# Attention's logits into TensorE's gaps, the low token table ahead of silu, the second shared down projection behind the expert loop

## The chip, the cores and the metric

The kernel runs on one core of one Trainium2 chip. The metric is the device time of one execution in microseconds (us), taken as the median of several runs. The engines are called TensorE (PE), VectorE (DVE), ScalarE (ACT), GpSimd (POOL) and SyncE (SP, which here only issues DMAs).

## The reference, cut to what matters

One block works on 1024 tokens (B=2 sequences, S=512) of D=256 features: an additive attention with running sums, then a mixture of 16 experts, two of them per token, beside one shared expert. Each half is normed and added to its input.

```python
x = x + _layernorm(_L0_attn_ref(_layernorm(x), ...))      # cumulative sums over the sequence
x = x + _layernorm(_L0_ffn_ref(_layernorm(x), ...))
# _L0_ffn_ref:
logits = xt @ Wr.T + bias                 # router, E = 16
probs = softmax(logits); topk_val, topk_idx = top_k(probs, 2)
w = topk_val / (sum(topk_val) + EPS)
routed = sum over the two experts of w * ((silu(xt @ Wg[e]) * (xt @ Wu[e])) @ Wd[e])
shared = (silu(xt @ sWg) * (xt @ sWu)) @ sWd
return routed + shared
```

## The kernel before, in words

All engines have an order of work written out by hand and meet at semaphores. Tokens lie in NJ=8 groups of 128 (JB=4 per sequence), features in C=2 halves of 128. PSUM has eight banks of 128x512 float32.

**Attention** works feature by token, sequence 0 before sequence 1. Its last step on VectorE is `values(b)` (line 897), which writes the attention's output into `e_feat` and counts up `a_ready`, once for each half.

**Behind the attention** TensorE runs lines 444 to 453: `att_transposed(b, pair)` (line 421) turns the attention's output to rows in PSUM, `x_transposed(b)` (line 432) turns the input x to features, which ScalarE copies into `x_feat` (`x_features`, line 641). Then come four calls of `token_logits` (line 440), two on the attention's output and two on x; each has 8 products of 16 columns, which the profile counts as 16 matmuls. The logits collect in bank 3 (`ROUTER`), and since x_transposed(0) uses banks 2 and 3, the logits wait until ScalarE has emptied them. Meanwhile VectorE takes the norm's statistics (line 906), adds the attention to x (line 911), and ScalarE sums squares of the result (line 619) and makes their root (lines 625 and 627). VectorE waits at line 974 for all four logits, then scales them (lines 975 to 982), picks the top two (lines 984 and 987), marks them (`chosen`, line 993) and leaves the differences that the gates need (lines 995 and 996).

**Routing.** TensorE runs plain matmuls whose result is not used (`keep_warm`, line 384: 9, later 5), turns the first half of the normed rows (`rows_turned(0)`, line 520; ScalarE writes these rows at line 633), and counts ranks of tokens in their expert (lines 549 to 555). VectorE makes slots from them (lines 1000 to 1012) and two one-hot tables: `tile_hot` (line 1012), from which ScalarE makes `tile_lo` (line 760) and GpSimd `tile_hi` (line 1149), and `pos_hot` (line 1018). TensorE's 16 matmuls of line 569 turn these into the token number of each slot; VectorE makes `token_of` (lines 1024 and 1025).

**The shared expert** runs between: gate and up products (`shared_half`, line 529), `shared_silu_of` (line 652, the first Silu, with a load of its table), `shared_gated` (line 918), the down products (`shared_rows`, line 538) and copies of them into `y_shared` by ScalarE (`shared_out`, line 657).

**The expert loop.** SyncE writes the normed rows to DRAM in two halves (line 307). GpSimd waits for them and for `token_of` and gathers 32 tiles of 128 tokens by indirect DMA (line 1159). 16 steps of two tiles each run on all engines: `turn` (line 467), a split into two parts (lines 699 and 923), gate and up (line 481), silu and product (lines 706 and 930), turn (line 491), down (line 502), and results to DRAM (line 312). A step p holds `gate_up(p)`, `down(p-2)`, `turn_act(p-1)` and `turn(p+2)`. Ahead of step 0 stand `turn(0)` and `turn(1)`, and in front of these line 577, where TensorE waits for all copies of the shared expert's output.

**The tail.** GpSimd gathers each token's two results (line 1168, 16 indirect DMAs); VectorE weighs them with the gates, which it makes after the loop from two exponentials (lines 780, 781, 1047 to 1051), adds `y_shared` (lines 1063 and 1071), norms and adds.

Of the kernel before, what the change touches and what calls it, by code (L numbers as in the profile page):

```python
# [22 lines left out]
ALU = mybir.AluOpType  # L23
ACT = mybir.ActivationFunctionType
# [7 lines left out]
def block_kernel(nc, x, attn_w, misc, expert_w, out):  # L32
# [27 lines left out]
    with ExitStack() as ctx:  # L60
# [47 lines left out]
        shared_act = [w_attn[:, n].rearrange("p c d -> p (c d)") for n in range(B)]  # L108
# [126 lines left out]
        XT_BANKS, XNT_BANKS = [(2, 3), (6, 7)], [(0, 1), (4, 5)]  # L235
        GATE_BANK, UP_BANK, Y_BANKS = [2, 7], [6, 0], [1, 4, 5, 6]
# [88 lines left out]
        def _(pe):  # L325
# [100 lines left out]
            def x_transposed(b):  # L426

                pe.wait_ge(a_ready, (b + 1) * C)
                for j in range(JB):
                    pe.wait_ge(x_in[2 * b + j // (JB // 2)], 16)  # L430
                    for c in range(C):
                        last = pe.transpose(bank[XT_BANKS[b][c]][:, j * P:(j + 1) * P],
                                            x_tok[:, b * JB + j, c * P:(c + 1) * P], ident[:])
                last.then_inc(xT_psum, 1)
# [8 lines left out]

            att_transposed(0, 0)
            x_transposed(0)
            att_transposed(1, 2)
            x_transposed(1)
            pe.wait_ge(xT_ready, C)
            token_logits(att_logits, e_feat, 0)
            token_logits(att_logits, e_feat, 1)  # L450
# [82 lines left out]
            def shared_rows(b):  # L533

                pe.wait_ge(shared_ready, b + 1)
                for j in range(JB):
                    dst = bank[Y_BANKS[b * JB // 2 + j // 2]][:, (j % 2) * D:(j % 2 + 1) * D]
                    last = pe.matmul(dst, shared_act[b][:, j * P:(j + 1) * P], w_down[:, E, :], start=True, stop=True)
                    if j % 2:
                        last.then_inc(shared_down, 1)  # L540
# [21 lines left out]
            shared_half(1, GATE_BANK[1], 0, shared_gate)  # L562
# [8 lines left out]
            last.then_inc(token_psum, 1)  # L571
            shared_half(1, UP_BANK[1], 1, shared_up)
            pe.wait_ge(down_in, 16)
            shared_rows(0)
            shared_rows(1)

            pe.wait_ge(shared_y, NJ // 2)
# [21 lines left out]
            routed_steps(pe, STEPS_BEFORE, step, STEPS_AFTER)  # L599


        @block.scalar
        def _(act):
# [32 lines left out]
            def x_features(b):  # L636

                act.wait_ge(v_psum, B * C)
                act.wait_ge(xT_psum, b + 1)
                for c in range(C):  # L640
                    act.activation(x_feat[:, c, b * S:(b + 1) * S], bank[XT_BANKS[b][c]][:], ACT.Copy).then_inc(xT_ready, 1)
# [104 lines left out]
            x_features(0)  # L746
            x_features(1)
            roots(ATT_NORM)
            act.wait_ge(w_lo_pool, 1 + max(n for n in range(E) if plan[n][0] >= N_OWN))
# [3 lines left out]
            normalise(0)  # L753
            xn_features(0)
            normalise(1)
            xn_features(1)
            shared_silu_of(0)
            act.wait_ge(w_lo_pool, E - N_DVE)
            act.wait_ge(tile_hot_ready, 1)
            act.activation(tile_lo, tile_hot, ACT.Copy, scale=tok_lo).then_inc(tile_lo_ready, 1)  # L760
            shared_silu_of(1)
            for n in range(NJ // 2):
                shared_out(n)
# [15 lines left out]
            act.wait_ge(logits_ready, 2)  # L779
            act.activation(exp_e, diff_e, ACT.Exp).then_inc(exp_ready, 1)  # L780
            act.activation(rs[:, 4], rs[:, 6], ACT.Exp).then_inc(exp_ready, 1)
# [11 lines left out]
        def _(v):  # L793
# [166 lines left out]
            v.wait_ge(xT_psum, B)  # L960
# [61 lines left out]
            shared_gated(0)  # L1022
# [4 lines left out]
            shared_gated(1)  # L1027

# [3 lines left out]
            v.tensor_scalar(tile_e_i[:], tile_e[0:1, 0], float(E - 1), None, ALU.min).then_inc(tile_e_ready, 1)  # L1032
            lo(FIRST)
# [12 lines left out]
            v.wait_ge(exp_ready, 2)  # L1046
            chain(v.tensor_reduce(rs[:, 5], exp_e, AX_X, ALU.add))
            chain(v.scalar_tensor_tensor(rs[:, 6], rs[:, 5], TOPK_EPS, rs[:, 4], ALU.mult, ALU.add))
            chain(v.tensor_scalar(rs[:, 7], rs[:, 6], 1.0, None, ALU.add))
            chain(v.reciprocal(gate_w[:, 0], rs[:, 7]))  # L1050
            v.tensor_tensor(gate_w[:, 1], gate_w[:, 0], rs[:, 4], ALU.mult).then_inc(gates_ready, 1)

            v.wait_ge(gates_ready, 1)
            v.wait_ge(shared_y, NJ // 2)
# [5 lines left out]
            for o, a in enumerate(OUT_GROUPS):  # L1060
                for j in range(a.start, a.stop):
                    v.wait_ge(yc_in[0][j], 16)
                    v.scalar_tensor_tensor(total[:, j], y_choice[0][:, j], gate_w[:, 0, j:j + 1], y_shared[:, j],
# [145 lines left out]
```

## Time and profile before

| | us |
|---|---|
| median of 3 runs | 170.52 (169.11, 170.52, 170.73) |
| the profiled execution, its own time | 170.46 |
| its span, first to last instruction | 168.7 |
| TensorE busy | 127.2 (75%) |
| VectorE busy | 98.9 (59%) |
| GpSimd busy | 84.9 (50%) |
| ScalarE busy | 79.3 (47%) |

The busy times are averages over a kernel whose parts have different limits; they don't say what sets the end. For that one follows the chain of waits back from the last instruction, and reads each engine's timeline around the places that the change touches. Start times count from the span's start.

### The profile page before, as it was taken

Reading aid. Unit: us, or ns where it says so; the run is one execution under the profiler, and the core shown is the slowest. Engines: PE = TensorE matmul, PEld = TensorE weight load, DVE = VectorE, ACT = ScalarE, POOL = GpSimd, SP = SyncE. Lnnn points to the kernel's source line nnn. Section 1 sums busy time; section 2 is a strip of 40 time slices with the busy share of each in tenths; the row PEclk is TensorE's granted clock in tenths of the full one; section 3 lists DMA queues with packets and bytes.
Section 4 is the critical chain, followed back from the end, with each engine's and each line's share of the span. In section 5 each row is a group of like instructions: output and inputs, shape, how many; then the busy total and the mean of one; then the engine's idle time right before and its main releaser. Section 6 shows DMA issues by size and latency. Waiting matters only on the chain.

```text
span 168.7 us, 2431 instructions
## 1 busy us (share of the span) xinstructions
PE 127.2 (75%) x671; PEld 90.6 (54%) x672; DVE 98.9 (59%) x258; ACT 79.3 (47%) x166; POOL 84.9 (50%) x96
## 2 busy tenths in 40 slices
PE   4899999999969999978898999999999800000000
PEld 1376444434459976535568999998998600000000
DVE  1866585999998829653433535535444321568763
ACT  3064947774833736662534455465455450022141
POOL 7203694999790000032777777777200007777750
PEclk9999999999999655999999999999999985555555
DMA  4992535079800002310343466679986252336313
GB/s 143 300 390 107 186 96 157 14 211 309 299 9 0 6 0 79 106 64 0 93 98 111 109 181 205 173 171 108 130 134 231 93 170 73 114 93 181 99 54 133
DMA packets 15242, 22.05 MB, mean 131 GB/s; under 512 B 1664, under 2 KB 11008, under 8 KB 15232
## 3 DMA queue, kind: packets, MB, share of 16 engines
q1 hardware_dynamic: 12928, 15.63, 28.1%
q0 software_dynamic: 2304, 6.29, 18.4%
q8 instruction: 5, 0.08, 0.2%
q14 instruction: 5, 0.04, 0.1%
HBM read 15.63 MB, written 6.29 MB: 130 GB/s over the span
## 4 chain that ended last, share of the span: by engine, by line
PE 58%; POOL 12%; DVE 12%; DMA 7%; issue 6%; ACT 3%; SPq 0%; DVEq 0%; POOLq 0%
PE bank L481 12%; PE bank L344 10%; PE bank L502 8%; PE bank L440 6%; POOL h_feat L1168 5%; POOL m_feat L1168 4%; PE bank L467 4%; POOL s_feat L1159 3%; DVE p_feat L890 3%; PE bank L384 3%; PE bank L353 2%; PE bank L529 2%; PE bank L363 2%; PE bank L491 2%; DMA s_feat<-normed,token_of 2%
## 5 line engine op out<-in xcount | busy, mean ns | idle before, releaser
L1159 POOL DMA_INDIRECT s_feat<-normed,token_of x32 | 30.7, 961 | 15.2 <-issue 8.8
L923 DVE TENSOR_TENSOR xl<-bank,xh 128x512 fp32r<-128x512 f32 x16 | 11.1, 691 | 22.5 <-ACT xh L699 22.5
L344 PE MATMUL bank<-h_feat,w_attn 128*128 128x512 f32 x48 | 21.3, 592 | 0.0
L1168 POOL DMA_INDIRECT h_feat<-y_slots,slot_of x8 | 8.0, 1005 | 21.9 <-DMA y_slots<-p_feat 19.8
L481 PE MATMUL bank<-w_hi,xh 128*128 x62 | 17.5, 305 | 0.0
L502 PE MATMUL bank<-w_down,act_rows 128*128 x62 | 16.4, 388 | 0.6 <-ACT act_rows L714 0.5
L481 PE MATMUL bank<-w_lo,xh 128*128 x62 | 16.2, 282 | 0.0
L344 PEld LDWEIGHTS bank<-h_feat,w_attn 128*128 128x128 f32 x48 | 9.0, 190 | 11.0 <-issue 10.5
L1118 POOL TENSOR_TENSOR w_lo<-w_stage,w_hi 128x512 fp32r<-128x512 f32 x8 | 10.0, 1269 | 8.6 <-DVE rows L833 8.1
L384 PE MATMUL bank<-ones_bf 128*128 128x512 bf16 x36 | 12.0, 492 | 2.8 <-POOL earlier L1096 2.1
L481 PE MATMUL bank<-w_hi,xl 128*128 x62 | 12.4, 281 | 0.0
L610 ACT ACTIVATE ln_t<-ln_t 128x4 f32<-128x4 f32 (+3 forms) x6 | 1.2, 204 | 23.7 <-DVE ln_t L817 23.7
L1149 POOL TENSOR_TENSOR w_stage<-e_feat,idx_f 128x512 bf16<-128x512 f32 x1 | 1.6, 1574 | 21.4 <-DVE e_feat L1012 21.4
L502 PEld LDWEIGHTS bank<-w_down,act_rows 128*128 128x128 f32 x62 | 10.6, 189 | 2.3 <-issue 1.2
L481 PEld LDWEIGHTS bank<-w_lo,xh 128*128 128x128 f32 x62 | 11.8, 190 | 0.0
L481 PEld LDWEIGHTS bank<-w_hi,xh 128*128 128x128 f32 x62 | 11.7, 188 | 0.1
L699 ACT ACTIVATE xh<-bank 128x512 fp32r<-128x512 f32 x16 | 9.6, 598 | 4.2 <-PE bank L467 3.6
L714 ACT ACTIVATE act_rows<-bank 128x256 f32<-128x256 f32 x16 | 6.1, 383 | 10.8 <-PE bank L491 10.8
L706 ACT ACTIVATE w_attn<-bank 128x256 f32<-128x256 f32 x16 | 6.1, 383 | 10.2 <-PE bank L481 10.2
L1118 POOL TENSOR_TENSOR w_lo<-rows,w_hi 128x512 fp32r<-128x512 f32 x8 | 10.0, 1272 | 0.9 <-ACT w_hi L665 0.9
L467 PE MATMUL bank<-ident,s_feat 128*128 128x128 f32 x64 | 9.8, 275 | 0.8 <-DMA s_feat<-normed,token_of 0.8
L930 DVE TENSOR_TENSOR w_attn<-w_attn,bank 128x256 f32<-128x256 f32 x16 | 6.7, 421 | 6.0 <-ACT w_attn L706 5.9
(161 smaller groups left out, 287.6 us busy)
## 6 DMA issues: line engine op xcount, KB each, us to landing
y_slots<-p_feat SPq DMA_DIRECT2D x16, 256.0 KB, 2.7
w_down<-expert_w SPq DMA_DIRECT2D x1, 2176.0 KB, 11.4
w_stage<-expert_w SPq DMA_DIRECT2D x8, 256.0 KB, 3.6
rows<-expert_w SPq DMA_DIRECT2D x8, 256.0 KB, 3.1
x_tok<-x SPq DMA_DIRECT2D x4, 256.0 KB, 3.8
w_attn<-attn_w SPq DMA_DIRECT2D x2, 512.0 KB, 6.6
normed<-rows SPq DMA_DIRECT2D x2, 512.0 KB, 3.0
out<-e_feat SPq DMA_DIRECT2D x2, 384.0 KB, 2.5
```

Of the source, the lines that this page charges most:

```text
L344: last = pe.matmul(att_bank(pair, oc)[:], w[:, ic, oc * P:(oc + 1) * P], src[:, ic, b * S:(b + 1) * S], start=ic == 0, stop=ic == C - 1)
L384: pe.matmul(unused[:], ones_bf[:], warm_rows, start=True, stop=True)
L440: last = pe.matmul(dst[:, j * E:(j + 1) * E], src[:, c, j * P:(j + 1) * P], wr_centred[:, c, :], start=c == 0, stop=c == C - 1)
L467: last = pe.transpose(bank[2 + par][:, (t * C + c) * P:(t * C + c + 1) * P], x_tiles[:, u, t, c * P:(c + 1) * P], ident[:])
L481: last = pe.matmul(dst, a[:, u, t, c, :], w[:, bass.ds(experts[t], 1), c * GU:(c + 1) * GU], start=n == 0, stop=n == len(parts) - 1)
L502: last = pe.matmul(dst, act_rows[:, par, t, :], w_down[:, bass.ds(experts[t], 1), :], start=True, stop=True)
L699: act.activation(xh[:, u].rearrange("p t c s -> p (t c s)"), bank[2 + par][:], ACT.Copy).then_inc(hi_done, 1)
L923: v.tensor_tensor(xl[:, u].rearrange("p t c s -> p (t c s)"), bank[2 + par][:], xh[:, u].rearrange("p t c s -> p (t c s)").bitcast(F32), A ...
L930: v.tensor_tensor(act_t[:, par], silu_t[:, par], bank[4 + par][:].rearrange("p (t g) -> p t g", t=2)[:, :, P:GU], ALU.mult).then_inc(act_d ...
L1118: g.tensor_tensor(w_lo[:, e], stages[plan[n][0]], w_hi[:, e].bitcast(F32), ALU.subtract).then_inc(w_lo_pool, 1)
L1159: g.indirect_dma_start(out=x_tiles[:, p % RING, t], out_offset=None, in_=normed, in_offset=bass.IndirectOffsetOnAxis(token_of[:, m:m + 1], ...
L1168: g.indirect_dma_start(out=y_choice[k][:, j], out_offset=None, in_=y_slots, in_offset=bass.IndirectOffsetOnAxis(slot_of[:, k, j:j + 1], 0) ...
```

## The change

- TensorE: the attention's logits of sequence 0 are computed straight after `att_transposed(0, 0)`; those of sequence 1 after all transposes. x is transposed in four units (one sequence, one half), into banks 2, 6, 7 and 2 again, all behind `att_transposed(1, 2)`; the fourth waits until the first is copied.
- ScalarE: the copies follow unit by unit, the fourth behind the root of the attention's norm. The two exponentials of the gates stand in front of `xn_features(0)` rather than behind the loop. `tile_lo` stands in front of `xn_features(1)` and of the first Silu.
- TensorE: the gate product of the shared expert's second half stands behind the token matmuls, not in front of them. `shared_rows(1)` stands behind the loop; its result is read by VectorE from PSUM. Only two copies of `shared_out` are left, and line 577 waits for these and for `shared_ready`.
- VectorE: the five gate operations stand behind `token_of`, then `shared_gated(0)`, then the tile's experts (lines 1029 to 1032), then `shared_gated(1)`.

```diff
-        XT_BANKS, XNT_BANKS = [(2, 3), (6, 7)], [(0, 1), (4, 5)]
-        GATE_BANK, UP_BANK, Y_BANKS = [2, 7], [6, 0], [1, 4, 5, 6]
+        XT_UNITS = [(b, c) for b in range(B) for c in range(C)]
+        XT_BANKS, XNT_BANKS = [2, 6, 7, 2], [(0, 1), (4, 5)]
+        GATE_BANK, UP_BANK, Y_BANKS = [2, 7], [6, 0], [1, 4, 4, 5]
...
             att_transposed(0, 0)
+            token_logits(att_logits, e_feat, 0)
+            att_transposed(1, 2)
             x_transposed(0)
-            att_transposed(1, 2)
             x_transposed(1)
+            x_transposed(2)
+            pe.wait_ge(xT_ready, 1)
+            x_transposed(3)
+            token_logits(att_logits, e_feat, 1)
             pe.wait_ge(xT_ready, C)
-            token_logits(att_logits, e_feat, 0)
-            token_logits(att_logits, e_feat, 1)
             token_logits(x_logits, x_feat, 0)
...
             def shared_rows(b):
 
                 pe.wait_ge(shared_ready, b + 1)
+                if b:
+                    pe.wait_ge(act_done, PAIRS)
...
             rows_turned(1)
-            shared_half(1, GATE_BANK[1], 0, shared_gate)
...
             last.then_inc(token_psum, 1)
+            shared_half(1, GATE_BANK[1], 0, shared_gate)
             shared_half(1, UP_BANK[1], 1, shared_up)
             pe.wait_ge(down_in, 16)
             shared_rows(0)
-            shared_rows(1)
-
-            pe.wait_ge(shared_y, NJ // 2)
+
+            pe.wait_ge(shared_ready, B)
+            pe.wait_ge(shared_y, JB // 2)
...
             routed_steps(pe, STEPS_BEFORE, step, STEPS_AFTER)
+            shared_rows(1)
...
-            x_features(0)
-            x_features(1)
+            for n in range(3):
+                x_features(n)
             roots(ATT_NORM)
+            x_features(3)
...
             normalise(0)
+            act.wait_ge(logits_ready, 2)
+            act.activation(exp_e, diff_e, ACT.Exp).then_inc(exp_ready, 1)
+            act.activation(rs[:, 4], rs[:, 6], ACT.Exp).then_inc(exp_ready, 1)
             xn_features(0)
             normalise(1)
-            xn_features(1)
-            shared_silu_of(0)
             act.wait_ge(w_lo_pool, E - N_DVE)
             act.wait_ge(tile_hot_ready, 1)
             act.activation(tile_lo, tile_hot, ACT.Copy, scale=tok_lo).then_inc(tile_lo_ready, 1)
+            xn_features(1)
+            shared_silu_of(0)
             shared_silu_of(1)
-            for n in range(NJ // 2):
+            for n in range(JB // 2):
                 shared_out(n)
             hi(FIRST)
...
-            shared_gated(0)
             v.wait_ge(token_psum, 1)
             chain(v.tensor_reduce(token_f, tokens.rearrange("p (h m) -> p m h", h=2), AX_X, ALU.add))
             v.tensor_copy(token_of[:], token_f).then_inc(token_ready, 1)
 
-            shared_gated(1)
-
+            v.wait_ge(exp_ready, 2)
+            chain(v.tensor_reduce(rs[:, 5], exp_e, AX_X, ALU.add))
...
+            shared_gated(0)
             chain(v.tensor_tensor(cmp[:], before[:, 1:]...
...
+            shared_gated(1)
             lo(FIRST)
...
+            def shared_part(j):
+                if j < JB:
+                    return y_shared[:, j]
+                v.wait_ge(shared_down, j // 2 + 1)
+                return bank[Y_BANKS[j // 2]][:, (j % 2) * D:(j % 2 + 1) * D]
```

## Rows read from the trace of the kernel before

**Rows 1.** The chain that ended last, in order: start us, us, what
```profile
61.79 3.84 PE bank L384 x9
...
67.06 1.08 PE bank L384 x5
...
68.61 3.54 PE bank L529 x8
...
74.05 1.28 ACT L652
...
76.61 1.20 PE bank L569 x16
...
85.86 3.27 DMA s_feat<-normed,token_of
...
89.17 0.66 PE bank L467 x4
89.83 1.42 PE bank L481 x12
...
133.33 1.14 PE bank L502 x4
...
158.55 2.87 DMA m_feat<-y_slots,slot_of
```
**Rows 2.** TensorE's timeline: start, us, engine, line, operation, count [idle before, releaser]
```profile
47.95 1.04 PE L432 MATMUL bank<-ident,x_tok 128*128 128x128 f32 x8
50.26 1.09 PE L421 MATMUL bank<-ident,e_feat 128*128 128x128 f32 x8 [1.27 <-DVE e_feat L897]
...
52.06 3.64 PE L440 MATMUL bank<-wr_centred,e_feat 128*128 128x16 f32 x32
55.56 6.23 PE L440 MATMUL bank<-wr_centred,h_feat 128*128 128x16 f32 x32
...
79.42 3.62 PE L538 MATMUL bank<-w_down,w_attn 128*128 128x256 f32 x16
```
**Rows 3.** Half-microsecond windows: us, busy PE PEld DVE ACT POOL, PEclk, DMA, GB/s
```profile
56.00:56.50 0.50, 0.50 (x6) 0.50 (x6) 0.50 (x3) 0.41 (x1) 0.00 (x0) 0.90 0.16 33
...
66.50:67.00 0.50, 0.50 (x5) 0.48 (x5) 0.47 (x3) 0.01 (x1) 0.00 (x0) 0.86 0.94 322
```
**Rows 4.** VectorE's timeline, same columns as rows 2
```profile
61.82 0.29 DVE L975 TENSOR_TENSOR p_feat<-bank,ln_t 128x128 f32<-128x128 f32 x1 [3.46 <-PE bank L440]
...
62.68 0.17 DVE L823 TENSOR_TENSOR ln_t<-ln_t 128x8 f32<-128x8 f32 x1
...
67.13 0.17 DVE L996 TENSOR_TENSOR w_attn<-top 128x8 f32<-128x8 f32 x1
...
71.83 2.15 DVE L1018 TENSOR_TENSOR w_stage<-pos_nos,pos_of 128x1024 bf16<-128x1024 bf16 x2
...
78.08 0.18 DVE L1025 CAST token_of<-w_attn 128x32 uint32<-128x32 f32 x1
79.69 0.69 DVE L918 TENSOR_TENSOR w_attn<-w_attn,bank 128x512 f32<-128x512 f32 x1 [1.43 <-PE bank L529]
```
**Rows 5.** ScalarE's timeline, same columns
```profile
60.50 0.21 ACT L627 ACTIVATE ln_t<-ln_t 128x8 f32<-128x8 f32 x1
...
66.99 1.08 ACT L647 ACTIVATE m_feat<-bank 128x512 f32<-128x512 f32 x2 [1.43 <-PE bank L520]
67.96 2.07 ACT L633 ACTIVATE rows<-x_tok,ln_t 128x256 f32<-128x256 f32 x4
...
75.84 0.71 ACT L760 ACTIVATE w_stage<-e_feat,idx_f 128x512 bf16<-128x512 f32 x1
```
**Rows 6.** GpSimd's timeline, same columns
```profile
80.61 1.19 POOL L1159 DMA_INDIRECT s_feat<-normed,token_of  x1 [0.30 <-issue]
82.11 0.95 POOL L1159 DMA_INDIRECT s_feat<-normed,token_of  x1 [0.30 <-issue]
```
**Rows 7.** The page's DMA issues: count, KB each, us to landing
```profile
normed<-rows SPq DMA_DIRECT2D x2, 512.0 KB, 3.0
```

More of the change, by code:

```diff
@@ L107, in block_kernel @@
         x_feat, xn_feat = h_feat, m_feat
-        shared_act = [w_attn[:, n].rearrange("p c d -> p (c d)") for n in range(B)]
+        shared_act = [w_attn[:, 0].rearrange("p c d -> p (c d)"), e_feat[:, 1, 0:S]]
         total = s_feat[:].rearrange("p c (j d) -> p (c j) d", d=D)
@@ L424, in att_transposed, with x_transposed @@
                         last.then_inc(aT_psum, 1)
-            def x_transposed(b):
-                pe.wait_ge(a_ready, (b + 1) * C)
+            def x_transposed(n):
+                b, c = XT_UNITS[n]
                 for j in range(JB):
                     pe.wait_ge(x_in[2 * b + j // (JB // 2)], 16)
-                    for c in range(C):
-                        last = pe.transpose(bank[XT_BANKS[b][c]][:, j * P:(j + 1) * P],
-                                            x_tok[:, b * JB + j, c * P:(c + 1) * P], ident[:])
+                    last = pe.transpose(bank[XT_BANKS[n]][:, j * P:(j + 1) * P],
+                                        x_tok[:, b * JB + j, c * P:(c + 1) * P], ident[:])
                 last.then_inc(xT_psum, 1)
@@ L634, in normalise, with x_features @@
                                    scale=ln_t[:, N_FFN, 5, j:j + 1]).then_inc(xn_ready, 1)
-            def x_features(b):
+            def x_features(n):
+                b, c = XT_UNITS[n]
                 act.wait_ge(v_psum, B * C)
-                act.wait_ge(xT_psum, b + 1)
-                for c in range(C):
-                    act.activation(x_feat[:, c, b * S:(b + 1) * S], bank[XT_BANKS[b][c]][:], ACT.Copy).then_inc(xT_ready, 1)
+                act.wait_ge(xT_psum, n + 1)
+                act.activation(x_feat[:, c, b * S:(b + 1) * S], bank[XT_BANKS[n]][:], ACT.Copy).then_inc(xT_ready, 1)
             def xn_features(b):
@@ L777, in _ @@
             act.preload_act_table_set("natural_log_exp_and_others")
-            act.wait_ge(logits_ready, 2)
-            act.activation(exp_e, diff_e, ACT.Exp).then_inc(exp_ready, 1)
-            act.activation(rs[:, 4], rs[:, 6], ACT.Exp).then_inc(exp_ready, 1)
             for o in range(len(OUT_GROUPS)):
@@ L959, in _ @@
             refine(ATT_NORM)
-            v.wait_ge(xT_psum, B)
+            v.wait_ge(xT_psum, B * C)
             add_attention(0)
@@ L1025, in _ @@
             v.tensor_copy(token_of[:], token_f).then_inc(token_ready, 1)
-            shared_gated(1)
+            v.wait_ge(exp_ready, 2)
+            chain(v.tensor_reduce(rs[:, 5], exp_e, AX_X, ALU.add))
+            chain(v.scalar_tensor_tensor(rs[:, 6], rs[:, 5], TOPK_EPS, rs[:, 4], ALU.mult, ALU.add))
+            chain(v.tensor_scalar(rs[:, 7], rs[:, 6], 1.0, None, ALU.add))
+            chain(v.reciprocal(gate_w[:, 0], rs[:, 7]))
+            v.tensor_tensor(gate_w[:, 1], gate_w[:, 0], rs[:, 4], ALU.mult).then_inc(gates_ready, 1)
+            shared_gated(0)
             chain(v.tensor_tensor(cmp[:], before[:, 1:].rearrange("p (o e) -> p o e", o=1).to_broadcast([P, TILES, E]),
@@ L1043, in _ @@
             routed_steps(v, STEPS_BEFORE, step, STEPS_AFTER)
[L1046 to L1051, printed above, removed]
-            v.wait_ge(gates_ready, 1)
-            v.wait_ge(shared_y, NJ // 2)
+            v.wait_ge(gates_ready, 1)
+            v.wait_ge(shared_y, JB // 2)
+            def shared_part(j):
[3 more added lines that the diff above has]
+                return bank[Y_BANKS[j // 2]][:, (j % 2) * D:(j % 2 + 1) * D]
             def sum_statistics(j):
@@ L1062, in _ @@
                     v.wait_ge(yc_in[0][j], 16)
-                    v.scalar_tensor_tensor(total[:, j], y_choice[0][:, j], gate_w[:, 0, j:j + 1], y_shared[:, j],
+                    v.scalar_tensor_tensor(total[:, j], y_choice[0][:, j], gate_w[:, 0, j:j + 1], shared_part(j),
                                            ALU.mult, ALU.add).then_inc(first_added, 1)
```

## The prediction

> **What bounds the kernel now.** I read the chain of waits first, because busy shares say nothing of a kernel whose stages differ. From about 52 to 89 us it runs through one serial passage, the routing: logits, ranks, token table, first gathers. Then TensorE runs the expert loop without a hole from 89.17 to 133.33, and the tail is GpSimd issuing gathers up to the DMA at 158.55 [rows 1]. So the loop and the tail only follow the moment at which turn(2) at 89.17 gets its tile; that tile's gather started at 85.86 and took 3.27 us [rows 1]. A microsecond taken from the routing passage is a microsecond of the end, as long as TensorE is ready for turn(2).
>
> Next I read each engine's timeline within that passage. Three waits stand out. VectorE idles 3.46 us ahead of line 975 for TensorE's logits [rows 4], while TensorE itself idled 1.27 us ahead of 50.26 for the attention's last output [rows 2]. TensorE's logits on x took 6.23 us against 3.64 us for the same 32 on the attention [rows 2]: the granted clock went from 2.4 to 1.2 GHz at about 56.4, after 4.3 us of nothing but logits, and came back at about 66.6, after warm matmuls [rows 3, 1]. And the token matmuls at 76.61 follow tile_lo on ScalarE (75.84, 0.71), which stands behind a table load at 74.05 and the first Silu [rows 1, 5], though VectorE's own tables had ended at 71.83 + 2.15 = 73.98 [rows 4].
>
> **The logits.** A logits matmul takes (55.56 - 52.06) / 32 = 0.109 us at the full clock, and at half the clock (61.79 - 56.4) / 24.3 = 0.222 [rows 1, 2]. The 16 of sequence 0 need 1.75 and start at 47.95 in place of x's first transposes: done at 49.7, ahead of 50.26. The 16 transposes from 50.26 to 52.06 took 1.80, 0.1125 each [rows 2]; now 24 stand there, 2.70, so to 52.96. The wait for the first x unit costs nothing: its copy (half of a pair that takes 1.08, as in line 647 [rows 5]) starts at about 51.75 and ends at 52.3, before the third unit's transposes end at 52.5. The fourth unit's copy, behind the root of the norm (two pieces of 0.21 as in line 627 [rows 5]), ends at some 54.8, needed at 56.4. 48 logits are left: 31.4 of them by 56.4 and 16.6 at 0.222, end 60.1 against 61.79. If the clock held, 58.2. VectorE then needs 62.68 - 61.82 = 0.86 to its line 823 [rows 4], so 60.99, or at the earliest the end of ScalarE's root, 60.50 + 0.21 = 60.71 [rows 5], which nothing in the change moves. Gain there 1.7, at most 1.95; I take 1.7.
>
> **Ranks.** TensorE's 9 warm matmuls (3.84 at half the clock [rows 1]) end at 63.9. The eight transposes of the rows took 67.06 - 65.63 = 1.43 at half the clock, 0.9 at the full one; then 5 warm ones, 1.08. So ranks start between 65.5 and 66.45, by the moment at which the clock returns; before, 67.06 + 1.08 = 68.14. VectorE's choice moves by 1.7 from just under 67.13 [rows 4] to 65.4 and is in time. I take 66.0, 2.1 earlier.
>
> **Token table.** Two paths lead to the token matmuls now. VectorE: from ranks to the end of pos_hot it was 73.98 - 68.14 = 5.84 [rows 1, 4], so 71.85. TensorE: ScalarE's exponentials wait for line 996 (67.30 becomes 65.6 [rows 4]). Their cost isn't shown ahead of the loop; by width each lies between 0.21 (128x8) and 0.52 (128x256, a quarter of 2.07 [rows 5]), so 0.4 to 1.0 for both, and near 0.45 as one has 128 columns and the other 8. The copies of line 647 run from 66.05 (before, 66.99); the shared gate and up products start at 66.65, take 3.54 [rows 1], the second transposes 0.9: 71.1. tile_lo runs after the second four rows (66.05 + 1.08 + 2.07 = 69.2, plus 0.71: 69.9 [rows 5]). GpSimd's tile_hi goes with VectorE's tile_hot, done before pos_hot. So VectorE ends last, and of the 1.20 us of token matmuls half lies behind its second table: end 72.45 against 77.81 [rows 1], 5.35 earlier. Table load, Silus and the second copies are off the path.
>
> **Gathers.** Line 1025 ended at 78.26 [rows 4]; now at 72.9. GpSimd waits for the normed rows too: they are written by 69.2, and the store lands 3.0 us later [rows 7], 72.3: hidden, by 0.6 us. New is what VectorE does beside the first gathers: five gate operations (about 0.2 each, as line 823 with its step [rows 4]) and shared_gated(0), 0.69, in front of the work that lay there already. The gather at 80.61, beside VectorE's line 918, took 1.19, the next one at 82.11 took 0.95 [rows 4, 6]: 0.24 for each gather that meets it. Two met it before, three or so now: +0.25.
>
> Here a rule speaks against the change. The Trainium skill, page "SBUF — State Buffer", section "SBUF: two separate sides", has VectorE and GpSimd share a port pair as an exclusive lock, so that a gather whose descriptors GpSimd has to write stands until a VectorE instruction that holds the pair is done. By that rule most of VectorE's added 1.7 us (those that fall behind the first gather, an estimated 1.1) would be lost in full, and the sum would be 166.2; the row's 0.24 is nearer to a short hold. No run here has yet told the two apart.
>
> **Is TensorE ready?** Behind the tokens: gate and up of the second half (3.54), from 72.45 to 76.0; shared_rows(0), half of 3.62 [rows 2], to 77.8; ScalarE's copy of the second pair of sums, some 0.55 (half of line 647's pair [rows 5]), to 78.4. The Silus are done by 75 and VectorE's products by 77.2, before that. Then 4 warm 0.87, turn(0) at most 0.66, 5 warm 1.08, turn(1) 0.66, gate and up of step 0 1.42 [rows 1]: 83.1. turn(2) has its tile at 89.17 - 5.35 + 0.25 = 84.05. Slack 1.0 us.
>
> **Loop and tail.** Nothing in the steps changes. shared_rows(1) runs behind 133.33 + 1.14 [rows 1], moved: 129.4 to 131.2. VectorE needs it for the fifth token group, whose first gather is the ninth of sixteen: seven gathers, at 0.95 + 0.30 each [rows 6], ahead of the last, which landed at 161.4 [rows 1]. That is 152.7, moved 147.5: hidden by 16 us. That VectorE reads these sums from PSUM lies between nothing and a few times 0.1 us, in waits for gathers; nothing taken. The gate operations leave a place behind the loop that the gathers hid.
>
> **Sum.** 5.35 - 0.25 = 5.1 us. The profiled execution took 170.46 (span 168.7, 1.76 around it), the median is 170.52, so it stands for the runs. 170.46 - 5.1 = 165.4.
>
> **Rivals.**
> (a) Gathers are late: each waits for the rest of a VectorE instruction that it meets (of five gate operations and the 0.69 of line 918, 1.7 us, some 0.6 lie ahead of the first gather; 1.1 are lost in place of 0.25), or the store of the rows lands a microsecond later than 3.0. 166.2 to 167. For it: the slack of 0.6. Against: 0.24 in the row.
> (b) TensorE becomes the bound of turn(2). If the shared products behind the tokens run at half the clock, 3.54 becomes 7.1, and 1.0 of it is slack: 2.5 lost, 167.9. For it: a hole of about a microsecond ahead of the tokens; against: the clock stayed full through the idle 1.27 us at 49 [rows 2, 3].
> (c) The change doesn't do what it says: the token matmuls stay where another input holds them, and only the logits' 1.7 comes through, less 0.25: 169.0. For it: nothing in the rows; three engines must agree within a microsecond.
> (d) The other side. Logits in the gap leave TensorE with less to do ahead of 50.26, and the clock falls there, not at 56.4. Then 24 transposes at 0.179 (1.43 / 8) and 48 logits at 0.222 end at 65.2, 3.4 later than before. If the clock comes back ahead of the ranks as it did, the earlier tile_lo pays this back: about 170.3. If it stays low until the shared products, these cost 3.54 more, the 5 warm matmuls 1.08 and the second transposes 0.5: 175.6. It decides once two of those eight matmuls run at half the clock. For it: the fall at 56.4 followed logits. Against: the longest stretch of logits alone starts at 52.96 now, not at 47.95.
>
> **How the numbers follow.** Forecast 0.69 (own range 164.4 to 166.2: ranks early or late by 0.5 and 0.3 of gathers), (a) 0.10, (b) 0.10, (c) 0.05, (d) even 0.03 and slower 0.03. A measurement here tells about 1% from no change, 168.8 to 172.2. Faster: 0.69 + 0.10 + 0.10 = 0.89; same: (c) and the even half of (d), 0.08; slower 0.03. The range runs from 164.2 to 167.9, to the edge of (b).
>
> **What would show it.** Right: VectorE's idle ahead of line 975 near 1.7 us; line 823 near 61; ranks at 65.5 to 66.5; token matmuls ending near 72.4, ahead of the first Silu's table load; the first gather near 73.8; turn(2) near 84, after an idle TensorE; from there to the end the same distances as before. Wrong: a granted clock of 0.5 before 55 us, turn(2) released by ScalarE or TensorE's own queue, gathers of over 1.2 us, or a wait for PSUM sums in the tail.

## The result and the profile after

The changed kernel took 165.01 us in the median of 4 runs (164.35 to 167.06), the kernel before 169.81 beside it (169.01 to 170.73); the ratio is 0.970, with a 95% interval of 0.961 to 0.979. The profiled execution took 164.35 (span 162.6), against 170.46 (168.7). The prediction was 165.4, with 5.1 us won; the medians differ by 4.8, the two profiled executions by 6.1. Executions of one kernel differ with the mean granted clock, and the ratios and intervals, here and below, leave out the slow ones (over 1.5% above the fastest of their kernel), while medians and ranges hold all.

The chain of waits of the changed kernel, in order of time (start, us, what):

```profile
55.73 4.05 ACT rows L625 x16
...
60.14 0.22 ACT ln_t L633
...
66.12 3.67 PE bank L532 x8
69.80 0.87 PE bank L523 x8
70.67 0.97 PE bank L573 x16
...
82.29 3.04 DMA s_feat<-normed,token_of
85.38 0.66 PE bank L470 x4
...
127.55 1.14 PE bank L505 x4
...
147.05 4.30 DMA m_feat<-y_slots,slot_of
```

The logits (line 440) have left the chain; ScalarE's squares and root (lines 625 and 633) stand in their place. The table load and the first Silu have left it too: the token matmuls (now line 573) follow the shared products and the turned rows directly. Behind them the order is that of [rows 1]: gathers, loop, tail.

TensorE's timeline (start, us, engine, line, operation, count, idle before and what ended it), and one row of the kernel before, the start of its ranks:

```profile
47.89 1.86 PE L440 MATMUL bank<-wr_centred,e_feat 128*128 128x16 f32 x16
50.20 1.09 PE L422 MATMUL bank<-ident,e_feat 128*128 128x128 f32 x8 [0.45 <-DVE e_feat L904]
...
54.67 3.72 PE L440 MATMUL bank<-wr_centred,h_feat 128*128 128x16 f32 x32
58.25 3.67 PE L385 MATMUL bank<-ones_bf 128*128 128x512 bf16 x9
...
64.83 0.23 PE L554 MATMUL bank<-chosen,earlier 128*128 128x128 bf16 x1
...
82.93 0.66 PE L470 MATMUL bank<-ident,s_feat 128*128 128x128 f32 x4 [0.67 <-DMA s_feat<-normed,token_of]
```
```profile
67.97 0.22 PE L549 MATMUL bank<-chosen,earlier 128*128 128x128 bf16 x1
```

Beside [rows 2]: the idle 1.27 ahead of the attention's second transposes is 0.45, and the 32 logits on x take 3.72 where they took 6.23. Ranks start at 64.83 and not at 67.97. turn(2) starts at 82.93 and not at 89.17, 6.24 earlier, and still waits 0.67 for its gather.

Half-microsecond windows (us, busy PE PEld DVE ACT POOL, granted clock, DMA share, GB/s) show why the logits were so short here:

```profile
58.50:59.00 0.50, 0.50 (x3) 0.21 (x2) 0.47 (x2) 0.50 (x3) 0.00 (x0) 0.62 0.00 0
...
62.00:62.50 0.50, 0.49 (x3) 0.25 (x4) 0.49 (x7) 0.50 (x2) 0.00 (x0) 0.97 0.00 0
```

The clock fell at about 58.6, behind the logits, and came back at about 62.0, while the nine warm matmuls ran; before, it was low from 56.4 to 66.6 [rows 3].

VectorE and GpSimd, same columns as TensorE:

```profile
58.44 0.29 DVE L982 TENSOR_TENSOR p_feat<-bank,ln_t 128x128 f32<-128x128 f32 x1
...
59.88 0.17 DVE L985 TENSOR_SCALAR ln_t<-squares_sum 128x8 f32<-128x8 f32 x1 [0.82 <-ACT rows L625]
60.45 0.17 DVE L830 TENSOR_TENSOR ln_t<-ln_t 128x8 f32<-128x8 f32 x1 [0.40 <-ACT ln_t L633]
```
```profile
72.98 1.17 POOL L1170 DMA_INDIRECT s_feat<-normed,token_of  x1 [2.69 <-DVE token_of L1031]
74.45 1.28 POOL L1170 DMA_INDIRECT s_feat<-normed,token_of  x1 [0.30 <-issue]
76.04 0.95 POOL L1170 DMA_INDIRECT s_feat<-normed,token_of  x1 [0.30 <-issue]
```

VectorE's 3.46 us of waiting for logits [rows 4] are gone; it waits 0.82 and 0.40 for ScalarE. The first two gathers are long (1.17 and 1.28, before 1.17 and 1.19), the third is not.

Not all of the 6.24 reaches the end. From turn(2) to the last down products it was 133.33 - 89.17 = 44.16 and is 127.55 - 82.93 = 44.62; from there to the span's end 35.37, now 35.05. So 0.46 is given back within the loop and 0.3 is won in the tail: 6.1.

### The profile page after: what moved, and what is told of

It is laid out like the page before. It is cut to its first block, busy times and chain, and to the rows that moved or that the text cites. A ratio compares the mean times of both kernels' runs of the same rounds, so it can differ in the third digit from the quotient of the medians.

```text
span 162.6 us, 2435 instructions
## 1 busy us (share of the span) xinstructions
PE 125.3 (77%) x671; PEld 87.7 (54%) x672; DVE 98.8 (61%) x258; ACT 78.1 (48%) x164; POOL 84.6 (52%) x96
## 4 chain that ended last, share of the span: by engine, by line
PE 51%; DVE 18%; POOL 11%; issue 6%; DMA 6%; ACT 5%; SPq 0%; DVEq 0%; POOLq 0%; ACTq 0%
PE bank L484 12%; PE bank L345 11%; PE bank L505 9%; POOL s_feat L1170 4%; PE bank L470 4%; POOL h_feat L1179 3%; PE bank L385 3%; DVE p_feat L897 3%; POOL m_feat L1179 3%; DMA m_feat<-y_slots,slot_of 3%; ACT rows L625 2%; PE bank L532 2%; PE bank L354 2%; PE bank L364 2%; PE bank L494 2%
## 5 line engine op out<-in xcount | busy, mean ns | idle before, releaser
L385 PE MATMUL bank<-ones_bf 128*128 128x512 bf16 x36 | 12.8, 518 | 2.9 <-POOL earlier L1107 2.1
```

The lines of the kernel that those rows point to most:

```text
L385: pe.matmul(unused[:], ones_bf[:], warm_rows, start=True, stop=True)
```

## The experiments

All ran beside the kernel before on the same chip; there its median was 170.55 for the first four, 170.96 for the next four, 170.13 for the next three and 171.23 for the last.

**1. The logits' part alone.**

The kernel before, and of the change only this (with the copies of x in units on ScalarE):

```diff
+        XT_BANKS, XNT_BANKS = [2, 6, 7, 2], [(0, 1), (4, 5)]
...
             att_transposed(0, 0)
-            x_transposed(0)
+            token_logits(att_logits, e_feat, 0)
             att_transposed(1, 2)
+            x_transposed(0)
             x_transposed(1)
+            x_transposed(2)
+            pe.wait_ge(xT_ready, 1)
+            x_transposed(3)
+            token_logits(att_logits, e_feat, 1)
```

> The kernel before with the logits' part of the change alone (order of transposes and logits on TensorE, x in four units). Theory (the passage is serial, each part's gain comes through): ranks start 1.7 to 3.3 us earlier than the 68.14 of before, tile_lo still stands behind the table load and the first Silu and moves with them, so the token matmuls end 1.7 to 3.3 earlier than 77.81 and the time is 166.9 to 168.6. Rival (logits are hidden behind the attention's norm and the squares on ScalarE, which don't move): ranks under 1 us earlier, 169 or more.

167.39 us (167.08 to 170.35), ratio 0.986 (0.975 to 0.996). TensorE's timeline, profiled execution of 167.08:

```profile
64.83 0.23 PE L552 MATMUL bank<-chosen,earlier 128*128 128x128 bf16 x1
...
73.47 1.19 PE L572 MATMUL bank<-w_stage 128*128 128x64 bf16 x16 [1.02 <-ACT w_stage L764]
```

Ranks start 3.1 us earlier than the 67.97 of before, and the token matmuls, still behind tile_lo on ScalarE, 3.1 earlier than 76.61. The theory holds, near the upper end of its gain; in this execution too the clock fell only at 58.7, behind the logits.

**2 and 3. The table's part alone, and with shared_rows(1) behind the loop.**

The kernel before with the first of these edits, then with both (the copies and VectorE's reads as in the change):

```diff
+            act.activation(tile_lo, tile_hot, ACT.Copy, scale=tok_lo).then_inc(tile_lo_ready, 1)
             xn_features(1)
             shared_silu_of(0)
-            act.activation(tile_lo, tile_hot, ACT.Copy, scale=tok_lo).then_inc(tile_lo_ready, 1)
...
             rows_turned(1)
-            shared_half(1, GATE_BANK[1], 0, shared_gate)
...
             last.then_inc(token_psum, 1)
+            shared_half(1, GATE_BANK[1], 0, shared_gate)
```
```diff
             shared_rows(0)
-            shared_rows(1)
...
-            pe.wait_ge(shared_y, NJ // 2)
+            pe.wait_ge(shared_ready, B)
+            pe.wait_ge(shared_y, JB // 2)
...
             routed_steps(pe, STEPS_BEFORE, step, STEPS_AFTER)
+            shared_rows(1)
```

> The kernel before with the table's part alone: tile_lo ahead of the second copies and of the first Silu, the second gate product behind the token matmuls, VectorE's products of the shared expert in the new order. shared_rows(1) and all four copies stay ahead of the loop, the gates behind it. Theory: token matmuls end near 74.6, 3.2 earlier than before, but TensorE is not ready: 3.54 of gate and up, 3.62 of down and the warm matmuls stand in front of turn(2), which starts near 87 (2.0 earlier) without waiting for a gather: 168.2 to 168.8. Rival (down products and copies are hidden anyway): turn(2) waits for its gather at about 86 and the time is 167.0 to 167.4.

> As the run before, and shared_rows(1) behind the loop with two copies left. Theory: TensorE has 1.8 us less in front of turn(2), which then waits for its gather near 86: 166.9 to 167.5, about 1.2 under the run with the table alone. Rival (hidden anyway): the same time as with the table alone, within 0.4.

The table alone: 168.27 us (166.64 to 170.26), ratio 0.984 (0.973 to 0.995). With the rows: 167.71 (165.19 to 167.87). TensorE's timeline of the first and of the second:

```profile
69.54 0.22 PE L549 MATMUL bank<-chosen,earlier 128*128 128x128 bf16 x1
...
75.09 1.20 PE L568 MATMUL bank<-w_stage 128*128 128x64 bf16 x16 [0.51 <-issue]
...
88.63 0.63 PE L467 MATMUL bank<-ident,s_feat 128*128 128x128 f32 x4
...
132.21 1.56 PE L502 MATMUL bank<-w_down,act_rows 128*128 x6 [0.45 <-ACT act_rows L714]
```
```profile
67.89 0.22 PE L551 MATMUL bank<-chosen,earlier 128*128 128x128 bf16 x1
...
73.44 1.19 PE L570 MATMUL bank<-w_stage 128*128 128x64 bf16 x16 [0.51 <-issue]
...
85.60 0.66 PE L467 MATMUL bank<-ident,s_feat 128*128 128x128 f32 x4 [0.32 <-DMA s_feat<-normed,token_of]
...
89.04 0.66 PE L467 MATMUL bank<-ident,s_feat 128*128 128x128 f32 x4 [1.13 <-DMA s_feat<-normed,token_of]
...
130.60 1.56 PE L502 MATMUL bank<-w_down,act_rows 128*128 x6 [0.45 <-ACT act_rows L717]
```

From ranks to the start of the token matmuls it is 5.55 us in both, against 76.61 - 67.97 = 8.64 before: 3.1 won, as the theory had it (3.2). In the first, turn(2) starts with no wait for a gather, 10.99 after the first gather's start at 77.64; in the second it waits and comes 9.62 after 75.98. So without the rows' move TensorE is the bound at turn(2), by about a microsecond. That microsecond does not reach the end of the loop: in the second, turn(3) waits 1.13 for its own gather, and from the first gather to the last down products it is 54.57 in the first and 54.62 in the second. The times show no more: 0.56 between the medians where 1.2 was expected, and both spread over 2.7 us and more, so the rival, hidden anyway, is not ruled out. In the profile of the first the clock fell as early as 54.5 and ranks came 1.6 later than in the kernel before.

**4. shared_rows(1) put back in front of the loop of the changed kernel.**

```diff
             shared_rows(0)
+            shared_rows(1)
-            pe.wait_ge(shared_ready, B)
-            pe.wait_ge(shared_y, JB // 2)
+            pe.wait_ge(shared_y, NJ // 2)
```

> The changed kernel with shared_rows(1) and all four copies put back in front of the loop. Theory: TensorE has a slack of 0.67 us at turn(2) in the changed kernel and now 1.8 us more to do: turn(2) at about 84.1 without a wait for a gather, the time 1.0 to 1.3 above the changed kernel, 165.6 to 166.0. Rival (hidden anyway, the slack is larger because warm matmuls and turns overlap): within 0.4 of the changed kernel.

166.18 us (165.19 to 167.24), ratio 0.976 (0.968 to 0.985) beside 0.970 for the change: above it, as expected, but the intervals overlap. TensorE's timeline and the windows:

```profile
51.59 3.27 PE L432 MATMUL bank<-ident,x_tok 128*128 128x128 f32 x16
...
67.43 0.23 PE L552 MATMUL bank<-chosen,earlier 128*128 128x128 bf16 x1
...
86.59 0.63 PE L470 MATMUL bank<-ident,s_feat 128*128 128x128 f32 x4
...
130.42 1.56 PE L505 MATMUL bank<-w_down,act_rows 128*128 x6 [0.45 <-ACT act_rows L717]
```
```profile
50.50:51.00 0.50, 0.50 (x6) 0.50 (x6) 0.50 (x3) 0.00 (x0) 0.07 (x1) 0.95 0.00 0
...
54.00:54.50 0.50, 0.50 (x5) 0.50 (x4) 0.00 (x0) 0.24 (x2) 0.00 (x0) 0.64 0.00 0
```

turn(2) no longer waits for a gather: 86.59 is 11.0 behind the first gather (75.59), where the changed kernel has 9.95. At turn(2) TensorE's slack is that small. At the end of the loop little of the 1.05 is left: the last down products start 54.83 behind the first gather, in the changed kernel 54.57 (127.55 - 72.98). And this execution shows something else: the clock fell at 50.95, while TensorE ran the transposes behind the logits of the gap, and stayed low to about 54.4. The 16 transposes of x took 3.27 us, not 2.00, the clock fell a second time among the logits at about 57.8, and ranks started at 67.43, 2.6 later than in the profile of the change. That is rival (d) at its milder end; the logits and transposes are the same instructions as in the changed kernel.

**5. The gates put back behind the loop.**

```diff
             normalise(0)
-            act.wait_ge(logits_ready, 2)
-            act.activation(exp_e, diff_e, ACT.Exp).then_inc(exp_ready, 1)
-            act.activation(rs[:, 4], rs[:, 6], ACT.Exp).then_inc(exp_ready, 1)
             xn_features(0)
...
             act.preload_act_table_set("natural_log_exp_and_others")
+            act.wait_ge(logits_ready, 2)
+            act.activation(exp_e, diff_e, ACT.Exp).then_inc(exp_ready, 1)
+            act.activation(rs[:, 4], rs[:, 6], ACT.Exp).then_inc(exp_ready, 1)
```

VectorE's five gate operations go with them.

> The changed kernel with the gates (two exponentials, five VectorE operations) put back behind the loop. Theory (they cost GpSimd a little and buy nothing): the second gather takes 0.95, not 1.28, as it no longer meets VectorE, ScalarE's copies ahead of the shared products start 0.4 earlier, turn(2) is 0.3 to 0.6 earlier than in the changed kernel where the clock is the same, and the tail stays where the gathers end it: 164.2 to 164.8, or 0.2 to 0.5 under the changed kernel. Rival (the gates were on the tail's path and moving them paid): 1 us or more above the changed kernel.

165.5 us (163.83 to 168.13), ratio 0.963 (0.955 to 0.971). GpSimd's first gathers:

```profile
73.44 1.17 POOL L1171 DMA_INDIRECT s_feat<-normed,token_of  x1 [2.65 <-DVE token_of L1031]
74.92 0.95 POOL L1171 DMA_INDIRECT s_feat<-normed,token_of  x1 [0.30 <-issue]
```

TensorE's ranks and VectorE's line 830 in this execution, in which the clock fell at about 56.5, near the 56.4 of the kernel before, and was back at about 63.3:

```profile
65.34 0.22 PE L554 MATMUL bank<-chosen,earlier 128*128 128x128 bf16 x1
```
```profile
60.73 0.17 DVE L830 TENSOR_TENSOR ln_t<-ln_t 128x8 f32<-128x8 f32 x1
```

The second gather takes 0.95 again, so the 0.33 came with the gate operations (how, stands under Gathers, below). The tail, from the last down products to the span's end, takes 35.2 and in the change 35.1, so having them back there costs little. The rest of the expectation did not come: turn(2) is 9.92 behind the first gather (83.36), in the change 9.95, so here the shorter gather was lost in the landing; in number 8, below, it is 9.7. The time doesn't tell it from the change (its executions spread over 4.3 us).

**6. No warm matmuls ahead of the turned rows.**

```diff
             pe.wait_ge(x1_ready, JB + 2)
-            keep_warm(WARM_UP, bank[2])
             rows_turned(0)
```

> The changed kernel without the 9 warm matmuls ahead of the turned rows; nothing that is used is left out. TensorE idles there and the clock should come back later. Theory (the passage is on TensorE's path from the turned rows to the token matmuls): with the clock low through the turned rows, the 5 warm matmuls and part of the shared products, ranks start 1 us later and the token matmuls end 1 to 4 us later than 71.6: 166 to 168.5. Rival (VectorE and ScalarE set the pace there, the clock is not needed): within 0.5 of the changed kernel.

166.5 us (165.58 to 169.18), ratio 0.972 (0.963 to 0.981). TensorE's timeline:

```profile
62.94 2.07 PE L523 MATMUL bank<-ident,rows 128*128 128x128 f32 x8 [2.44 <-ACT rows L638]
64.80 2.05 PE L385 MATMUL bank<-ones_bf 128*128 128x512 bf16 x5
66.69 0.22 PE L553 MATMUL bank<-chosen,earlier 128*128 128x128 bf16 x1
...
72.25 1.20 PE L572 MATMUL bank<-w_stage 128*128 128x64 bf16 x16 [0.51 <-issue]
```

The granted clock was 1.2 GHz from 56.2 to 66.4, the 5 warm matmuls took 2.05 and not 1.24, ranks started 1.9 later than in the change and the token matmuls ended 1.8 later, at 73.45. Part of this is the clock's early fall: in experiment 5, with a like fall and the warm matmuls, ranks came at 65.34, so at most 1.4 is the price of leaving them out. In the profile the theory holds at its lower end; the times (0.972 beside 0.970) don't show it. The clock came back ahead of the shared products, which took 3.68 as ever.

**7 and 8. The first unit of x moved into the gap, and this with the gates behind the loop.**

```diff
             token_logits(att_logits, e_feat, 0)
+            x_transposed(0)
             att_transposed(1, 2)
-            x_transposed(0)
```

> The changed kernel with the first of x's four transposed units moved ahead of the attention's second transposes, into the 0.45 us that TensorE still idles there. Theory: 0.45 us less TensorE work behind 50.2, but with the clock up VectorE waits for ScalarE's squares and root, so the line 830 of the norm stays at 60.45 and the time at 164.3 to 165; where the clock falls early, or among the logits, 0.4 to 0.8 are won, so the median goes down by 0 to 0.5 and the slowest runs become rarer. Rival (TensorE's logits still set the pace): ranks 0.45 earlier and the time 0.45 lower in every run.

> Both of the foregoing edits in the changed kernel. Theory: the two gains add, 0.3 to 0.8 under the changed kernel, 163.8 to 164.6. Rival (TensorE has only 0.67 us of slack at turn(2), and a gather that lands earlier finds it not ready): no lower than with the gates behind the loop alone.

The unit alone: 165.13 us (164.66 to 166.04), ratio 0.966 (0.961 to 0.971). VectorE's line 830 starts at 60.48 and ranks at 64.86, no earlier than in the change (60.45, 64.83), though the logits end 0.5 sooner: the first theory, not the rival. Whether it lowers the median or makes high executions rarer, these times don't tell. With the gates: 164.61 (164.2 to 165.87), ratio 0.9625 (0.957 to 0.968). Its turn(2) starts at 82.68, 0.25 earlier than in the change, but its span is 162.9. TensorE's timeline late in the loop:

```profile
118.50 0.66 PE L470 MATMUL bank<-ident,s_feat 128*128 128x128 f32 x4 [0.16 <-DMA s_feat<-normed,token_of]
```

The chain of waits has a gather there that started at 109.48 and took 8.98 us. The last down products start at 127.52, as in the change (127.55): what turn(2) won, a late gather took.

**9, 10 and 11. The change, number 8 again, and a filled gap, side by side.** In the third the 0.45 us are filled with work that is not used:

```diff
             token_logits(att_logits, e_feat, 0)
+            keep_warm(2, bank[2])
             att_transposed(1, 2)
```

> The changed kernel itself once more, beside the next two on one chip. Theory (an early fall of the clock, in the logits ahead of 50.2 or in the transposes behind them, hits about one execution in four): 164.3 to 165.5 in most, 166.5 to 168 in one or two of six, mean clock there 0.88 to 0.885. Rival (that spread is chance of the gathers' landing): the high ones have the same mean clock as the low ones, 0.89 to 0.90.

> The changed kernel with the first unit of x in the gap and the gates behind the loop, again. Theory: 164.2 to 165.0, none above 166, so 0.4 to 0.8 under the changed kernel on this chip. Rival (no difference beyond chance): medians within 0.3 of each other and as many high executions.

> The changed kernel with two warm matmuls (0.43 us) in the 0.45 us that TensorE idles ahead of 50.2; they take nothing off the work behind it. Theory (it is the clock that the filled gap holds): no execution above 166.2, median 0 to 0.4 under the changed kernel. Rival (the unit in the gap helps by taking 0.45 us of work away): high executions as in the changed kernel, median the same within 0.2 or up to 0.3 above.

| | median (six executions) | ratio, 95% interval |
|---|---|---|
| the change | 164.44 (164.39 to 166.62) | 0.972 (0.966 to 0.979) |
| unit in the gap, gates late | 164.44 (163.55 to 164.83) | 0.967 (0.962 to 0.973) |
| gap filled with warm matmuls | 166.06 (164.94 to 167.54) | 0.977 (0.971 to 0.984) |

In the change four of six lie at 164.39 to 164.45 with a mean granted clock of 0.900 to 0.901; the two high ones, 165.73 and 166.62, have 0.891 and 0.886. So the spread goes with the clock, as the theory had it, and not with chance of the gathers alone; no high execution of the change was profiled, so where its clock fell is not shown. The version with both edits had no high execution, but its median is the same, and the intervals overlap; with number 8 that makes twelve executions, none above 165.87, where the change has two of ten above it (167.06 and 166.62). That is too few to call it steadier, and that it is faster is not settled. The third run goes against my theory: a gap filled with warm matmuls did not make the high executions rarer (167.54 at 0.885, 166.75 at 0.899, 166.45 at 0.888). So nothing here shows that filling the gap helps; that the unit helps by taking work away would fit, but why the third run lies above the change, once at a clock of 0.899, is open.

**12. The loop's stores issued twice.**

```diff
+                sp.dma_start(y_spare.rearrange("(m t p) d -> m p t d", p=P, t=2)[bass.ds(i + p - FIRST, 1)]
+                             .rearrange("o p t d -> (o p) t d"), y_tiles[:, p % RING]).then_inc(y_out[p % RING], 16)
...
-                    v.wait_ge(y_out[u], 16 * ((p - FIRST) // RING) + i * (16 // RING))
+                    v.wait_ge(y_out[u], 32 * ((p - FIRST) // RING) + i * (32 // RING))
```

> The changed kernel with each of the loop's 16 stores issued a second time, into a spare tensor that nothing reads; the buffers wait for both. Theory (the loop now runs with hardly any lead over its gathers, whose landing grows from 3 to 9 us because stores and gathers share the DMA engines, 0.85 busy from 100 to 118): landing times grow further, TensorE waits for gathers several times in the loop, and its length from turn(2) to the last down product grows from 44.6 by over 1 us: 166 or more. Rival (the late landing is the gathers' own, whatever the stores do): landing near 9 us at most, loop within 0.5 of 44.6; only the last store adds some tenths, 164.5 to 165.3.

170.54 us (168.08 to 173.01), ratio to the kernel before 0.997 (0.990 to 1.004). Of this the profile gives the loop its part. DMA issues from 110 to 116 us (count, KB each, and us to landing, that is, from issue until all data are there) of the change and of this run, then this run's TensorE:

```profile
s_feat<-normed,token_of POOLq DMA_INDIRECT x3, 8.9
```
```profile
y_slots<-p_feat SPq DMA_DIRECT2D x2, 256.0 KB, 10.5
y_spare<-p_feat SPq DMA_DIRECT2D x2, 256.0 KB, 12.7
s_feat<-normed,token_of POOLq DMA_INDIRECT x5, 10.4
```
```profile
85.86 0.66 PE L473 MATMUL bank<-ident,s_feat 128*128 128x128 f32 x4 [1.11 <-DMA s_feat<-normed,token_of]
...
132.42 1.56 PE L508 MATMUL bank<-w_down,act_rows 128*128 x6 [0.45 <-ACT act_rows L723]
```

Landings grow from 8.9 to 10.4 us, and the loop from 44.62 to 132.42 - 85.86 = 46.56, at the full granted clock in both. The theory holds: the loop of the changed kernel has little lead over its transfers. Whether the kernel before has more was not tried. The front of this execution was 2.5 us late as well (ranks at 67.29, the clock fell at about 50.9 as in number 4), and the tail's first gather waited for the doubled stores, so the 170.54 is not the loop's price alone.

## Why the prediction was right, and where its sizes were off

**The chain and the sum** were right: 165.4 against 165.01. The passage from logits to first gathers set the start of the loop, and each of the two main parts comes through by itself: ranks 3.1 us earlier in experiment 1, and 3.1 less from ranks to the token matmuls in experiments 2 and 3, together the 6.2 by which the token matmuls ended earlier in the change; in the times, ratios of 0.986 and 0.984. That the number came so close is in part luck. The token matmuls ended 6.2 earlier and not 5.35, the loop, which was to keep its length, gave 0.46 back, and the profiled execution lies 1.05 under the forecast. The median lies higher, with executions of a lower mean clock, and none of these was profiled.

**Logits.** The term of 1.7 was mis-sized, as it took the clock's fall at 56.4 for a fixed place. In the fourteen profiles it stood between 54.5 and 58.7, but for two, both with the logits in the gap, in which it first fell at 50.9. Where it stood at 58.6, VectorE's line 823 (now 830) came at 60.45 and not at 60.99: the bound that the prediction named, ScalarE's root, which ended at 60.36, 0.35 before the 60.71 that the prediction held for fixed. So about 2.2 was won there in that execution. Where the fall stood nearly as forecast, in experiment 5, line 830 came at 60.73: 1.95 earlier than before, 0.17 of it already ahead of the attention's second transposes.

**Ranks** came at 64.83, before the 65.5 that I had as the earliest, as the clock was back by 62.0, while the nine warm matmuls ran. In the timeline they stood at 67.97 before (the prediction's 68.14 is the chain's reading), so 3.1 was won in place of 2.1. Only half a microsecond of this hangs on the late fall: in experiment 5 the clock was back by 63.3 and ranks came at 65.34. In experiment 6, without the warm matmuls, it was 66.69.

**Token table.** The prediction had VectorE end last, 5.84 behind ranks, and TensorE 0.75 ahead of it. In the change TensorE's shared products bind instead (0.65 idle ahead of them for ScalarE's copies, then 3.67 and 0.87), and the token matmuls start without a hole. They ended at 71.6, not at 72.45. In experiments 2, 3, 5 and 6 TensorE idles 0.51 in front of them, and the last input there is GpSimd's tile_hi, which the prediction left off the path because it is done before pos_hot. In experiment 2:

```profile
73.42 1.57 POOL L1148 TENSOR_TENSOR w_stage<-e_feat,idx_f 128x512 bf16<-128x512 f32 x1 [23.01 <-DVE e_feat L1012]
```

It ends at 74.99 and the token matmuls start at 75.09. The second half of VectorE's pos_hot ended only at 75.55, but the first eight matmuls don't need it. In the change tile_hi ended at 70.29, 0.2 ahead of the token matmuls.

**Gathers.** 0.25 was allowed for VectorE beside the first three; 0.22 and 0.33 were added on two, 0.22 and 0.24 had been there before, so it was 0.1. The prediction misread its row: line 918 (79.69 to 80.38) had ended when the gather at 80.61 started. VectorE was then in line 1029, the tile's experts, now line 1040. Before, and after:

```profile
80.30 0.68 DVE L1029 TENSOR_TENSOR p_feat<-w_attn,idx_f 128x512 f32<-128x512 f32 x1
```
```profile
74.23 0.69 DVE L1040 TENSOR_TENSOR p_feat<-w_attn,idx_f 128x512 f32<-128x512 f32 x1
...
75.76 0.67 DVE L925 TENSOR_TENSOR e_feat<-e_feat,bank 128x512 f32<-128x512 f32 x1
```

Line 1040 has both inputs in SBUF. The second gather started with 0.37 of it left before and 0.47 after, and took 0.24 and 0.33 longer. Beside line 925 (918 before), one of whose inputs is in PSUM (`bank`), the third gather of the change, from 76.04, took its 0.95. The gate operations only moved line 1040 further into the second gather; in experiments 2, 3, 5, 6, 8 and 10, where it had ended, that gather took 0.95. The first gather takes 1.17 in all fourteen profiles, whatever runs beside it. Rival (a) is out: 0.1 was lost and not 1.1, and the first gather was released by token_of, not by the store of the rows. The Trainium skill, page "SBUF — State Buffer", section "SBUF: two separate sides", names as holders of the port pair VectorE instructions in a two-port mode or, against GpSimd work that reads SBUF, those with two inputs in SBUF (the gather reads token_of there), and has the later one stand until the earlier is done. The trace agrees with that: a hold of 0.13 or 0.14 less than what was left of line 1040, and none from line 925. So the prediction's 166.2 came from counting all that VectorE does there, not only what the page names.

**TensorE's readiness.** A slack of 1.0 was predicted, 0.67 measured; experiments 2 and 4 show it used up once shared_rows(1) stands in front, with turn(2) 1.05 later against the first gather (11.0 and 9.95). But the premise that the end follows turn(2) one for one was wrong at this scale: from the first gather to the last down products it is 54.57 and 54.62 in experiments 2 and 3, 54.83 in experiment 4 and 54.57 in the change. That the third part of the change wins time is not shown, neither by these profiles nor by the times.

**What I had left out.** "Nothing in the steps changes" was wrong by 0.46 us. In the change the chain enters the loop through the gather of turn(3), which started at 82.29. TensorE waits 0.15 for it, and turn(3) comes 2.45 behind turn(2), before 2.16. The rest is lost late in the loop, where landings are long (8.9 us for issues from 110 to 116; before, 8.8 from 116 to 122). Experiment 12 fits, in which later landings made the loop longer; that they cost this rest is not shown.

**Rivals.** (c) is out: both parts act. (b) is out, but only by 0.67: the shared products behind the tokens ran at the full clock, in 3.68. (d) is real: the clock did fall in the transposes, in two of the profiles that share the change's order, experiments 4 and 12, and ranks came 2.6 and 2.5 later than in the change. It cost less than (d) had, as the clock came back for some 3.4 us in between: in experiment 4 the logits ended at 62.2, where (d) had 65.2, and ranks (67.43) came no later than before (67.97). From ranks to the token matmuls that run keeps 3.0 of the 3.1, so it still wins there by the table's part.

## What to carry to other kernels

Before a serial passage is shortened, list what is next on each engine: here the logits' gain ended at ScalarE's root and the token table's at TensorE's shared products. Follow a gain to the end of the next stage too: a microsecond of readiness at turn(2) was no longer there at the end of the loop. When a wait is put down to what ran beside it, check the start times: the instruction that the prediction blamed for a long gather had ended before that gather began. A stretch whose time depends on the granted clock has no one duration: read the clock of several executions before taking its fall as a fixed place. And a loop that starts earlier may meet transfers that don't: look at the landing times at its end, not only at its first wait.

## What the runs showed of the hardware that I had not expected

TensorE can be busy without a hole and still lose its clock: while it ran nothing but logits of 16 columns behind 128-column weight loads the granted clock went to 1.2 GHz, at 56.4 in the kernel before and at 54.5 in experiment 2. In the change it fell just behind them, at 58.6, and in experiments 4 and 12, after the logits moved ahead of the transposes, also within the transposes, at 50.9.

A gather's issue takes GpSimd 0.95 us, and longer where it starts in the middle of a VectorE instruction with both inputs in SBUF: 1.28 with 0.47 us of line 1040 left, and in the tail of the change 1.21 with 0.39 of line 1082 left. Beside instructions that read an operand from PSUM it stayed at 0.94 to 0.95, but for the loop's first gather, which takes 1.17 in every profile.

The landing time of one indirect gather of 128 rows isn't a constant of the kernel: 2.7 to 3.7 us at the loop's start, 8.9 at its end, 10.4 with the stores doubled, with the DMA engines 0.85 busy from 100 to 118 us in the change at only 152 GB/s.

The first Silu's table load took 1.28 us [rows 1], and ScalarE's next instruction followed within 0.01 us in the changed kernel (71.70 and 72.99).
